# Three changes in a fused cross-attention, mixing, causal attention and expert kernel: order of the maxima, adding transfers, the causal mask by GpSimd

**Trace summary.** The page is one execution under the profiler, slowest core; times in us unless marked ns, Lnnn a source line. Parts: engine busy times, 40 slices in busy tenths (PEclk is TensorE's granted clock), DMA queues, the critical chain, the costliest instruction groups (busy, mean ns, idle before and its releaser), DMA issues. The chain is left out here.

```text
span 947.0 us, 10940 instructions
## 1 busy us (share of the span) xinstructions
PE 688.2 (73%) x3982; PEld 440.7 (47%) x3983; DVE 483.5 (51%) x963; ACT 272.2 (29%) x376; POOL 156.9 (17%) x139
## 2 busy tenths in 40 slices
PE   6558999389999986488888888644304969788760
PEld 3325665256747663144444444344304656657450
DVE  5437887385699887567777676363200111101014
ACT  2214333163514334234444443311001212122100
POOL 1000000130142423100000101131372111111110
PEclk9669999799999999579999999955555988889895
DMA  7942000477001043232222100001511343341208
GB/s 207 251 113 68 3 3 3 186 238 260 1 1 67 11 151 113 95 93 68 69 68 69 35 2 1 1 1 58 173 56 52 123 141 120 112 146 58 85 11 277
DMA packets 61783, 85.01 MB, mean 90 GB/s; under 512 B 9587, under 2 KB 47347, under 8 KB 59934
## 3 DMA queue, kind: packets, MB, share of 16 engines
q1 hardware_dynamic: 55278, 75.61, 26.2%
q10 hardware_dynamic: 3376, 4.00, 1.4%
q0 software_dynamic: 3072, 4.67, 1.4%
HBM read 54.19 MB, written 25.74 MB: 84 GB/s over the span
## 5 line engine op out<-in xcount | busy, mean ns | idle before, releaser
L2307 DVE TENSOR_REDUCE mx_sb<-ps 128x1 f32<-128x384 f32 (+3 forms) x176 | 108.2, 641 | 51.9 <-PE ps L2200 49.6
L2295 ACT ACTIVATE probs_sb<-ps 128x1024 f32<-128x1024 f32 (+3 forms) x128 | 88.7, 703 | 115.2 <-PE ps L2220 113.4
L2640 ACT ACTIVATE hid_sb<-ps,b_sb 128x128 f32<-128x128 f32 (+1 forms) x64 | 33.7, 527 | 188.0 <-PE ps L2595 187.7
L2595 PE MATMUL ps<-xt_sb,w_sb 128*128 128x128 f32 (+1 forms) x256 | 79.7, 480 | 9.5 <-issue 8.0
L2706 DVE COPY xt_sb<-ps 128x1024 f32<-128x1024 f32 x8 | 9.8, 1225 | 140.6 <-PE ps L2584 140.6
L2602 PE MATMUL ps<-w_sb,hid_sb 128*128 128x256 f32 x320 | 75.4, 397 | 0.9 <-ACT hid_sb L2640 0.9
L2602 PEld LDWEIGHTS ps<-w_sb,hid_sb 128*128 128x128 f32 x320 | 63.7, 202 | 11.3 <-issue 1.7
L2595 PEld LDWEIGHTS ps<-xt_sb,w_sb 128*128 128x128 f32 x256 | 46.9, 230 | 41.0 <-issue 40.1
L2584 PE MATMUL ps<-ident_sb,x_sb 128*128 128x128 f32 x64 | 12.0, 350 | 68.5 <-DMA x_sb<-queues 68.5
L2563 POOL DMA_INDIRECT returned<-yo_sb,home_sb x32 | 31.1, 973 | 176.4 <-DVE yo_sb L2723 102.2
L2198 PE MATMUL ps<-k6d_sb,q6d_sb 96*128 96x128 bf16 (+3 forms) x128 | 39.4, 347 | 27.1 <-PEq L62 19.9
(11 more groups left out here) (227 smaller groups left out, 1351.1 us busy)
## 6 DMA issues: line engine op xcount, KB each, us to landing
w_sb<-in_w SPq DMA_DIRECT2D x16, 1024.0 KB
parts_dram<-parts_sb SPq DMA_DIRECT2D x24, 256.0 KB, 2.2
q_sb<-parts_sb SPq DMA_DIRECT2D x18, 256.0 KB, 7.5
queues<-zeros_sb SPq DMA_DIRECT2D x1, 4352.0 KB, 17.4
x_sb<-queues SPq DMA_DIRECT2D x8, 544.0 KB, 8.3
returned<-zeros_sb SPq DMA_DIRECT2D x1, 4096.0 KB, 27.3
band_sb<-linear_dram SPq DMA_DIRECT2D x3, 1024.0 KB, 13.8
k6d_sb<-parts_dram SPq DMA_DIRECT2D x24, 128.0 KB, 2.6
```

Source lines behind the costliest of these rows:

```text
L2295: act.activation(probs[:, u % 2, 2 * pair:2 * pair + 2, lo:T], ps[:, 2 * pair:2 * pair + 2, lo:T], ACT.Exp, scale=DH ** -0.5).then_inc(*pr ...
L2307: dve.tensor_reduce(mx[:, group % NG, column:column + (len(items) - 1) * apart + 1:apart], ps[:, 4 + entry % 2, 0:len(items) * (k1 - k0)]. ...
L2595: m = pe.matmul(ps[:, 2 + f % 2, 0:n], w1[:, a, c, f * P:(f + 1) * P], xt[:, a, c, 0:n], start=c == 0, stop=c == DC - 1)
L2640: act.activation(hid[:, a, f, 0:n], ps[:, 2 + f % 2, 0:n], ACT.Gelu, bias=b1[:, a, f:f + 1]).then_inc(*hid_ready[a].up())
```

**Starting point.**

- time, median of 3 runs: 947.95 us (947.54 to 950.05)
- profiled execution: time, span: 948.82 us, 947.0 us
- busy TensorE, VectorE, ScalarE, GpSimd: 688.2, 483.5, 272.2, 156.9 us
- granted TensorE clock, mean: 0.857 of full speed
- cross-attention, groups of heads begin: about 75 us
- causal attention, one of its 16 groups: 423.59 to 435.35 us
- routing begins, last scatter to the queues lands: 657.28 us, 718.61 us
- last rows of the last expert land, end: 926.46 us, 947.0 us

**Reference program.**

```python
# 1 cross-attention, 16 heads of 16, relative-position bias, key mask; x = x + attn
scores = where(mask, einsum('bqhd,bkhd->bhqk', q, k) + bias[None], -1e9)
x = x + (softmax(scores) @ v).reshape(B, T, D) @ Wo.T
# 2 channel mixing: out = sigmoid(xr @ W_r.T) * (relu(xk @ W_k.T)**2 @ W_v.T)
# 3 retention against the context, with a decay mask
# 4 causal attention
scores = where(tril(ones((T, T), bool)), einsum('bqhd,bkhd->bhqk', rope(q), rope(k)) / sqrt(16), -1e9)
x = x + (softmax(scores) @ v).reshape(B, T, D) @ Wproj
# 5 eight experts of 256 -> 1024 -> 256, two for each token, 512 places each
flat = layernorm(x).reshape(-1, D);  gates = softmax(flat @ Wgate)
exp_in = zeros((E, capacity, D)).at[e_flat, p_eff].set(flat[t_flat], mode='drop')
exp_out = gelu(exp_in @ W1 + b1) @ W2 + b2
moe = zeros((N, D)).at[t_flat].add(exp_out[e_flat, p_g] * gate[:, None])
return x + moe.reshape(B, T, D)
```

**Modification.** Three things change. In `tail_cross` the maxima of the second group, with the first group's, come ahead of the third batch's Q projection, and the last batch's turning, projection and splitting move into the loop over the groups; the Q weights get a tile of their own. In the causal attention the triangular tile is no longer added to the second pass's scores; GpSimd sets the exponentials above the diagonal to zero with a select instead, and the products with the values wait for it. In the expert stage the residual is stored to the output ahead of the experts, the experts' rows are scattered straight onto the output by transfers that add, each expert's after those of the one before, and the buffer `returned`, its zeroing, its reading back and the additions on VectorE are gone.

```diff
         return Signal(nc, outer, "tail_" + name, per_turn, size)
     probs = t("probs", [P, 2, HG, T])
-    wa = probs[:, 0].rearrange("p h n -> p (h n)")[:, 0:3 * DC * D].rearrange("p (w c d) -> p w c d", w=3, c=DC)
+    wq = t("wq", [P, DC, D])
+    wkv = probs[:, 0].rearrange("p h n -> p (h n)")[:, 0:2 * DC * D].rearrange("p (w c d) -> p w c d", w=2, c=DC)
     ctxl = probs[:, 1, 0:2].rearrange("p h n -> p (h n)").rearrange("p (c b n) -> p c b n", c=DC, b=B)
     wao = t("wao", [P, NG // 2, D])
     flip = t("flip", [P, P])
...
         return 1 if b == 0 else 2 + 2 * b
     def q_of(b):
-        return 3 + 2 * b
+        return 3 + 2 * b if b < B - 1 else turn_of(b)
     def outs(group):
...
         pe.wait_ge(*ident_in(0, 1))
         pe.wait_ge(*wq_in(0, 1))
-        for b in range(B):
+        def turn_x(b):
             if b >= 2:
                 pe.wait_ge(*part_ready[0](0, b))
                 pe.wait_ge(*rest_ready(0, b))
             pe.wait_ge(*norm.done(0, (b + 1) * TT))
             turn_over(pe, ps, bank_pair(turn_of(b)), xn[b % 2], ident).then_inc(*t_ps.up())
+        def queries(b):
+            pe.wait_ge(*xt_ready(0, b + 1))
+            project(pe, ps, bank_pair(q_of(b)), wq, xnt[b % 2]).then_inc(*q_ps.up())
+        for b in range(B - 1):
+            turn_x(b)
             if b == 0:
                 pe.wait_ge(*wv_in(0, 1))
-                tokens(pe, ps, bank_pair(V), wa[:, 2], ctxl.rearrange("p c b n -> p c (b n)")).then_inc(*v_ps.up())
+                tokens(pe, ps, bank_pair(V), wkv[:, 1], ctxl.rearrange("p c b n -> p c (b n)")).then_inc(*v_ps.up())
                 pe.wait_ge(*part_ready[0](0, 1))
                 pe.wait_ge(*rest_ready(0, 1))
             elif b == 1:
...
                 for u in range(HG):
                     maximum(0, u)
                 turn_max(0)
-            pe.wait_ge(*xt_ready(0, b + 1))
-            project(pe, ps, bank_pair(q_of(b)), wa[:, 0], xnt[b % 2]).then_inc(*q_ps.up())
-            if b == B - 2:
                 for u in range(HG):
                     maximum(1, u)
                 turn_max(1)
+            queries(b)
         pe.wait_ge(*wao_in(0, 1))
         pe.wait_ge(*v_ready(0, 1))
-        pe.wait_ge(*part_ready[0](0, B + 1))
-        pe.wait_ge(*rest_ready(0, B + 1))
+        pe.wait_ge(*part_ready[0](0, B))
+        pe.wait_ge(*rest_ready(0, B))
         pe.wait_ge(*band_in(0, 3))
         for group in range(GROUPS):
             ahead = group + 2 if group + 2 < GROUPS else None
...
             if ahead:
                 maximum(ahead, 0)
                 maximum(ahead, 1)
+            if group == 1:
+                queries(B - 1)
             scores(group, 1)
             for b, half in outs(group):
                 pe.wait_ge(*turned(0, group - 1))
...
             if ahead:
                 maximum(ahead, 2)
                 maximum(ahead, 3)
+            if group == 0:
+                turn_x(B - 1)
+            if group == 1:
+                pe.wait_ge(*part_ready[0](0, B + 1))
+                pe.wait_ge(*rest_ready(0, B + 1))
             if group:
                 values(group - 1)
             if ahead:
...
         x_turned(2)
         first_part(3, q_ps, 3, bank_pair(q_of(2)))
         second_part(3)
-        x_turned(3)
-        first_part(4, q_ps, 4, bank_pair(q_of(3)))
-        second_part(4)
-        act.wait_ge(*part_ready[2](0, B + 1))
         for group in range(GROUPS):
             for pair in range(2):
+                if (group, pair) == (1, 0):
+                    x_turned(3)
+                if (group, pair) == (1, 1):
+                    first_part(4, q_ps, 4, bank_pair(q_of(3)))
+                if (group, pair) == (2, 0):
+                    second_part(4)
                 act.wait_ge(*score_ps(0, 2 * group + pair + 1))
                 if group >= 2 and pair == 0:
                     act.wait_ge(*pv_done(0, group - 1))
...
         for u in range(HG):
             maximum(0, u)
         shifted(0)
-        remainder(3, q_ps, 3, bank_pair(q_of(2)))
-        third_part(3)
-        normalised(3)
         for u in range(HG):
             maximum(1, u)
         shifted(1)
-        remainder(B, q_ps, B, bank_pair(q_of(B - 1)))
-        third_part(B)
+        normalised(3)
+        remainder(3, q_ps, 3, bank_pair(q_of(2)))
+        third_part(3)
         for group in range(GROUPS):
             ahead = group + 2 if group + 2 < GROUPS else None
             if ahead:
                 for u in range(HG):
                     maximum(ahead, u)
+                    if (group, u) == (1, 1):
+                        remainder(B, q_ps, B, bank_pair(q_of(B - 1)))
                 shifted(ahead)
+            if group == 2:
+                third_part(B)
             if group:
                 finish(group - 1)
             for b, half in outs(group):
...
                 context(b)
             sp.wait_ge(*setup(0, 2))
             sp.dma_start(queues.rearrange("(p a) n -> p a n", p=P), spread(zeros[:], E * CAP // P)).then_inc(zeroed.sem, 16)
-            sp.dma_start(returned.rearrange("(p a) n -> p a n", p=P), spread(zeros[:, 0:D], TOPK * N // P)).then_inc(zeroed.sem, 16)
             for b in range(2):
                 for o in range(2):
                     store(b, o)
...
         def _(pool):
             for a in range(2):
                 pool.memset(v1[a][:], 1.0).then_inc(*v_ones.up())
-            for n in range(2 * B):
-                b, half = divmod(n, 2)
+            def keep(b, half):
                 here = slice(b * TT + 2 * half, b * TT + 2 * half + 2)
-                pool.wait_ge(*added(0, n + 1))
+                pool.wait_ge(*added(0, 2 * b + half + 1))
                 pool.tensor_tensor(xs[:, here, :], xs[:, here, :], x1[:, here, :], ALU.add).then_inc(*kept.up())
+            for u in range(tiles_all):
+                lo = u % TT * P
+                for pair in range(2):
+                    seen = probs[:, u % 2, 2 * pair:2 * pair + 2, lo:lo + P]
+                    pool.wait_ge(*probs_ready(0, 2 * u + pair + 1))
+                    pool.affine_select(seen, seen, [[0, 2], [1, P]], ALU.is_ge, 0.0, base=0, channel_multiplier=-1).then_inc(*cut_off.up())
+                group = u // TT - 1
+                if u % TT == TT - 1:
+                    for b, half in outs(group):
+                        keep(b, half)
+            for b in range(B):
+                for half in range(2):
+                    if 2 * b + half >= kept.sent:
+                        keep(b, half)
         @block.tensor
         def _(pe):
...
                     pe.wait_ge(*probs_ready(0, 2 * u + pair - 1))
                 for a in range(2):
                     h, bank = g * HG + 2 * pair + a, 2 * pair + a
-                    pe.matmul(ps[:, bank, lo:T], k6[b % 2][0:STACK + 2, h, lo:lo + P], q6[b % 2][0:STACK + 2, h, lo:T],
-                              start=True, stop=False, skip_group_check=True)
-                    m = pe.matmul(ps[:, bank, lo:lo + P], identb[:], first.trib[:, 1, :], start=False, stop=True, skip_group_check=True)
+                    m = pe.matmul(ps[:, bank, lo:T], k6[b % 2][0:STACK + 2, h, lo:lo + P], q6[b % 2][0:STACK + 2, h, lo:T],
+                                  start=True, stop=True, skip_group_check=True)
                 m.then_inc(*score_ps.up())
             def values(u):
                 group, kt = divmod(u, TT)
                 b, g, lo = group // NG, group % NG, kt * P
-                pe.wait_ge(*probs_ready(0, 2 * (u + 1)))
+                pe.wait_ge(*cut_off(0, 2 * (u + 1)))
                 if kt == 0:
                     if g == 0:
                         pe.wait_ge(*v_ready(0, b + 1))
...
             sp.dma_start(after[:], i["after"]).then_inc(after_in.sem, 16)
             for a in range(2):
                 weights(a, a)
+            for b in range(B):
+                sp.dma_start(out[b].rearrange("(t p) d -> p t d", p=P), y[:, b * TT:(b + 1) * TT, :]).then_inc(stored.sem, 16)
             sp.wait_ge(*few_ready(0, 1))
             sp.wait_ge(*scattered(0, 1))
             for a in range(2):
...
             for a in range(2):
                 sp.wait_ge(*yo_out[a](E // 2 - 1, 1))
-            for b in range(B):
-                for k in range(TOPK):
-                    sp.dma_start(back[k][:, b * TT:(b + 1) * TT, :],
-                                 returned[k * N + b * T:k * N + (b + 1) * T, :].rearrange("(t p) d -> p t d", p=P)).then_inc(back_in[b].sem, 16)
-            for b in range(B):
-                sp.wait_ge(*mixed(0, TOPK * (b + 1)))
-                sp.dma_start(out[b].rearrange("(t p) d -> p t d", p=P), y[:, b * TT:(b + 1) * TT, :]).then_inc(stored.sem, 16)
             sp.wait_ge(*stored(0, 1))
         @block.gpsimd
...
                 for k in range(TOPK):
                     pool.indirect_dma_start(queues, bass.IndirectOffsetOnAxis(to_row[:, k, n:n + 1], 0), rows[:, n, :], None,
```

(49 more changed lines are left out.)

**Predicted.** The prediction took the end's chain of waits, VectorE's idling before the cross-attention's groups and its idling behind TensorE in the causal stage as the path: 947.95 - 17 - 10 - 8 = 913 us, range 900 to 930.

**After the run.** Change in run time: -2.6%.

| | before | after |
|---|---|---|
| time, median of 3 runs | 947.95 us | 923.04 us (922.79 to 927.43) |
| ratio of the times | | 0.9741, 95% interval 0.9718 to 0.9763 |
| profiled execution: time, span | 948.82 us, 947.0 us | 922.79 us, 921.1 us |
| mixing begins (end of the cross-attention) | 179.37 us | 168.66 us |
| mixing and causal attention, to the routing | 478.0 us | 473.6 us |

The change saved 24.9 us by the medians and 25.9 us between the two traces. The stages give 10.7 us, 4.4 us, minus 3.3 us and 14.1 us.

A forecast was written before the change was run, and what follows sets the result against it.

The forecast's parts named there:

- 17 us at the end: End of the kernel: of 20.5 us on the path only the last landing stays, saving 17 us.
- 10 us in the cross-attention: Cross-attention: groups of heads begin 17 us earlier, the last Q returns 7 us, saving 10 us.
- 8 us in the causal attention: Causal attention: removing 256 mask matmuls, 51.6 us of overlapping records, takes an estimated 8 us off the loop.
- the groups of heads begin behind the third batch's remainder: Cross-attention: groups start after the third remainder, pushed from 51 to about 55 us, so 17 us earlier.
- the last Q inside them costs 7 us: Cross-attention: at most the 9.14 us wait plus two passes of 1.23 us, counted as 7 us through overlap.
- The select hides: Causal attention: GpSimd's select of 256 takes about 0.65 us, eight a group about 5 us, hidden in 10 us idle.
- The rival, selects of 2 us that pace the groups: Causal attention: GpSimd paces sixteen groups at 16 us each, time about 1015 us; chance of slower 0.05.
- only the last landing stays of the end: End of the kernel: plain landing 2.42 us, plus 3 to 4 us for adding, remains of 20.5 us.
- the early stores cost the routing nothing: Routing: the residual's early stores lie beside it, where nothing waits for them; no time was counted.

**Why the prediction was right, and which of its sizes were off.**

The forecast was 913 us with a range of 900 to 930, from three savings: 17 us at the end, 10 us in the cross-attention, 8 us in the causal attention. Measured were 923.04 us: faster, inside the range, 10 us short. The main cause of the gain is the sum of three stages that were each made shorter on the path: put back one at a time, the cross-attention's order cost 10.0 us, the expert stage 10.9 us and the mask 6.4 us. That is 27.3 us against 24.9 us for all together; each of the four has an interval of about 2 us either way, so the difference says nothing of an interplay. Of the 10 us by which the saving fell short, 6 us lie in the end with its effect on the loads and about 2 us in the mask; the rest is within the intervals.

**The cross-attention, 10 us, was right in its mechanism, and partly by luck in its size.** The step was that the groups of heads begin behind the third batch's remainder and 17 us earlier, and that the last Q inside them costs 7 us. The third remainder came at 54.33 us where 55 was said, the groups began 18.6 us earlier, and the stage ended 10.7 us earlier. With the old order alone put back the kernel took 933.07 us. From the groups' beginning to the output products it took 6.1 us longer than before; another 1.6 us of the 7.9 us in between was not the last Q, as the 16 output products at the stage's end took 5.33 us at a granted clock of 0.69 where they had taken 3.69 us at 1.00. The clock had no term in the forecast, and it moves this stage: in another trace, of the changed kernel with only one more transfer at its end, TensorE had a granted clock of 0.50 (1.2 GHz) from 57.0 to 62.6 us of the span, where the changed kernel's own trace had 1.00 (2.4 GHz), and the stage ended 3.8 us later. That the forecast of 10 us was met to a microsecond is partly luck: the 1.6 us more at the groups' beginning and the 1.6 us of the low clock cancelled.

**The select hides, as forecast; taking the mask off TensorE saved 6.4 us where 8 was taken.** A select was put at 0.65 us and took 410 ns; TensorE's products idled 0.9 us in all behind 128 of them. The Trainium skill, page GPSIMD Engine Reference, section 3.1 (Elementwise), puts GpSimd's best case at about 1.8 cycles an element, 769 ns measured for 512 elements; an estimate from that page for 256 is 385 ns, and the trace's 410 ns lies 7% above it. With the matmul mask alone put back VectorE idled 53.2 us ahead of its maxima in place of 46.3 us, nearly all of it behind TensorE, and the kernel took 929.40 us. The 8 us had been estimated without a working. The 256 mask matmuls took about 15 us of TensorE's stream, an estimate from starts 0.06 us apart in the timeline of the kernel before; without them TensorE's wait for VectorE's maxima rose from 14.0 to 22.0 us, and that ate the rest. Between the kernel before and the changed one the mixing and causal stages together shortened by only 4.4 us, because, among other things, the output products at the end of the causal stage ran partly at the low clock, 5.38 us in place of 3.69 us. They took 5.38 to 6.41 us in all six later traces, with the select and without it; why the kernel before had the full clock there is open. The rival, selects of 2 us that pace the groups, fell with the 410 ns; its time of about 1015 us counted a group at 10 us, and by the 11.76 us that a group took in the trace, with the other two savings, it would have been about 989 us.

**The end was mis-sized: 17 us forecast, 14.1 us at the end itself, 10.9 us net.** The step was that only the last landing stays of the end, with 3 to 4 us more for the adding. That step failed: time stays behind the landing too. From the last products to the end the changed kernel took 16.0 us; to the last landing the kernel before had taken 9.6 us. Two terms stand in those 6.4 us. The adding is 2.3 us, less than was allowed: with plain writes in its place the end took 13.7 us, and a transfer instruction 972 ns in place of 1,547. The other 4.1 us remain with plain writes, and the forecast had no term for them. They lie between the last landing and the end of the program: with plain writes SyncE waits there for 3.8 us, with adding ones for 3.0 us, where it had waited 0.2 us in the kernel before. An extra reading of 128 rows behind the last landing left the end 5.5 us behind GpSimd's last instruction, as without it. So this time runs beside a transfer, and the reading back and the stores of the kernel before had covered it; what it is spent on is not shown.

**A term was missing from the sum: the adding slows the loads that the next expert waits for.** A load of the experts' inputs goes out while GpSimd scatters the rows of the expert just computed. The three loads on the chain took 29.3 us before, 33.7 us after, and 29.5 us with plain writes in the same order to the same rows: 4.1 us, all due to the adding. From the routing to the end of the last products it took 262.8 to 263.2 us in the four traces with adding transfers, and 258.9, 258.9 and 259.5 us in the three without. GpSimd's queue has 6,144 packets in place of 3,072 for the same 4.7 MB. The Trainium skill, page Collectives: The Full Stack, Part 3, section The bandwidth ceiling, says of the reduce step of a collective that its add needs two source reads and so two read descriptors for each piece where a copy has one. The doubled packets of this trace point the same way, but they count the routing's scatter too; how the adding slows the loads is not shown. Plain writes alone made the kernel 5.5 us faster, 917.54 us; the output then lacks the sums, so this is a price and not a version.

The other assumptions held: the early stores cost the routing nothing (61.3 us from its first record to the last landing of its scatter in both traces), and the zeroing of the buffer had been free (473.5 us from mixing to routing with it, 473.6 us without).

**What to carry to other kernels.**

A gather pass at a kernel's end that only adds can go into adding transfers, but price the adding in two places: at the transfer instruction, and at whatever load is in flight beside it and is waited for. When the last waits of a kernel are taken away, look at what else they covered: time that ran beside them, here 4.1 us, can set the end then. A small mask on a matmul's result can move to an idle engine if its consumer comes late enough; what it saves is read from the idle time of the engine that waits for TensorE, not from the busy time of the matmuls removed (51.6 us of records, about 15 us of TensorE's stream, 6.4 us of time).

**What the runs showed of the hardware.**

- GpSimd's select of 256 float32 elements a partition in place took 410 ns, a third of the 1,264 ns of its two-input addition of 512.
- An instruction for an indirect adding transfer of up to 128 rows of 1 KB took 1,547 ns of GpSimd and one for a plain transfer 972 ns; with the adding its queue had 6,144 packets in place of 3,072 in all.
- Loads in flight beside the adding transfers took 33.7 us for three, beside plain ones 29.5 us.
- The program ended 5.5 to 5.6 us after GpSimd's last transfer instruction in five traces, with adding or plain transfers, and with a transfer of SyncE in between.
- Sixteen output products at the end of a stage took 3.69 us in some traces and 5.33 to 6.41 us in others with the same code around them, at granted clocks of 1.00 and 0.57 to 0.69.
- With the same code, the first groups of the cross-attention ran at a granted clock of 1.00 in one execution and at 0.50 until 62.6 us in another, and the stage ended 3.8 us later.
